# Layer 0's expert products over the served rows only: scatter into slots, multiply, gather by node

### What is the reference?

```python
def _L0_ffn_ref(x, gate_w, experts):        # x: (1, 1250, 512), experts: (8, 512, 512)
    ...
    m = n // e                               # 156
    gates = jnp.einsum('bhnd,hde->bhne', x4, gate_w)
    cg = sinkhorn(gf)
    vals, idx = jax.lax.top_k(jnp.transpose(cg, (0, 2, 1)), m)
    gate_values = (vals > 0.5).astype(x.dtype)
    routed = xf[jnp.arange(h)[:, None, None], idx]
    outputs = jnp.einsum('hmei,eio->hmeo', routed, experts)
    outputs = outputs * gate_values[..., None]
    ...
    def combine(idxf, srcf):
        s = jnp.zeros((N, o_dim), srcf.dtype).at[idxf].add(srcf)
        c = jnp.zeros((N,), srcf.dtype).at[idxf].add(1.0)
        return s / (c + 1.0)[:, None]
...
x = x + _L0_ffn_ref(_layernorm(x, axis=-1)[None], L0_ffn_gate_w, L0_ffn_experts)[0]
```

### What was edited?

Each served node gets a row of a table in DRAM, 156 slots for each expert; nodes that no expert serves go to rows behind them. GpSimd scatters the normalised rows there (10 indirect transfers), one transfer reads the first 1250 rows back, they are transposed and split as before, and each expert multiplies its own 156 slots in two halves of 78 rows. The results are stored in DRAM by ScalarE's queue; GpSimd gathers one row for each node (10 indirect transfers), and VectorE adds it with one weight a node. Both tables are first filled from `xn` during the pick search. `expert_products` only moves, as layer 2 still uses it. The stage also issues the loads of the next two matrices of the ring.

```diff
+        slot_outs = nc.dram_tensor("slot_outs", (NE * CAP + N, D), F32, kind="Internal").ap()
...
-                wt = sbuf(c, "wt", [TP, NT, NE])
+                wt = sbuf(c, "wt", [TP, NT])
...
                 with Stage("dve_chain",) as (block, dve_chain):
+                    @block.sync
+                    def _(sp):
+                        sp.dma_start(rel_table[0:N, :].rearrange("(t p) d -> p t d", p=TP), xn[:]).then_inc(filled, 16)
+                        sp.dma_start(slot_outs[NE * CAP:NE * CAP + N, :].rearrange("(t p) d -> p t d", p=TP), xn[:]).then_inc(filled, 16)
...
+                        link(dve.tensor_tensor_scan(out=tied[:], data0=one_row[:], data1=order[:], initial=0.0,
+                                                    op0=ALU.mult, op1=ALU.add))
+                        dve.scalar_tensor_tensor(out=order[:], in0=tied[:], scalar=first_row[:, 0:1], in1=order[:],
+                                                 op0=ALU.add, op1=ALU.mult)
...
+                with Stage("dve_chain", "place_ready", "rows_in", pool=True) as (block, dve_chain, place_ready, rows_in):
                     @block.vector
                     def _(dve):
...
+                        link(dve.scalar_tensor_tensor(out=row_of[:], in0=spare_row[:], scalar=-1.0, in1=own_slot[:],
+                                                      op0=ALU.add, op1=ALU.add))
+                        dve.sem_inc(place_ready, 1)
...
+                        dve.tensor_tensor(wt[:], gated[:], n_picks[:], ALU.mult)
+
+                    @block.gpsimd
+                    def _(pool):
+                        pool.wait_ge(filled, 32)
+                        pool.wait_ge(place_ready, 1)
+                        for t in range(NT):
+                            pool.indirect_dma_start(rel_table, bass.IndirectOffsetOnAxis(ap=row_of[:, t:t + 1], axis=0),
+                                                    xn[:, t, :], None).then_inc(scattered, 16)
+
+                    @block.sync
+                    def _(sp):
+                        sp.wait_ge(scattered, 16 * NT)
+                        sp.dma_start(xn[:], rel_table[0:N, :].rearrange("(t p) d -> p t d", p=TP)).then_inc(rows_in, 16)
+                        sp.wait_ge(rows_in, 16)
+                transposes(xn, xT, KD)
...
-                def add_expert(dve, t, u, e, i, stored):
-                    return dve.scalar_tensor_tensor(
-                        out=x[:, t, :], in0=bank(u % 4), scalar=wt[:, t, bass.ds(e, 1)], in1=x[:, t, :],
-                        op0=ALU.mult, op1=ALU.add)
-                expert_products(first["L0_exp"], I["L0_ffn_experts"], "vector", add_expert)
+                    @block.sync
+                    def _(sp):
+                        ring.issue(sp, n0 + NE + SLOTS)
+
+                    @block.tensor
+                    def _(pe):
+                        for e in range(NE):
+                            ring.wait(pe, n0 + e)
+                            w = ring.mat(n0 + e)
+                            for u in (2 * e, 2 * e + 1):
+                                if u >= 4:
+                                    pe.wait_ge(bank_drained, u - 3)
+                                for k in range(KD):
+                                    for a, b in PASSES:
+                                        last = pe.matmul(ps[0:half, u % 4, :], xT[:, a, k, half * u:half * (u + 1)], w[:, b, k, :],
+                                                         start=k + a + b == 0, stop=k == KD - 1 and a == 1)
+                                last.then_inc(product_ready, 1)
+
+                    @block.scalar
+                    def _(act):
+                        ring.split_high(act, n0 + SLOTS)
+                        for e in range(NE):
+                            for u in (2 * e, 2 * e + 1):
+                                act.wait_ge(product_ready, u + 1)
+                                if u >= 4:
+                                    act.wait_ge(stored[u % 4], 16 * (u // 4))
+                                act.activation(staging[0:half, u % 4, :], ps[0:half, u % 4, :], ACT.Copy).then_inc(bank_drained, 1)
+                            act.sem_inc(ring.freed[(n0 + e) % SLOTS], 1)
+                            for u in (2 * e, 2 * e + 1):
+                                act.wait_ge(bank_drained, u + 1)
+                                act.dma_start(slot_outs[half * u:half * (u + 1), :], staging[0:half, u % 4, :]
+                                              ).then_inc(stored[u % 4], 16)
+                            ring.split_high(act, min(n0 + e + SLOTS + 1, n0 + NE))
...
+                    @block.vector
+                    def _(dve):
+                        ring.split_low(dve, n0 + NE)
+                ring.used = n0 + NE
+                gate(pool=True)
+                with Stage(pool=True) as (block,):
+                    @block.gpsimd
+                    def _(pool):
+                        for t in range(NT):
+                            pool.indirect_dma_start(xn[:, t, :], None, slot_outs, bass.IndirectOffsetOnAxis(
+                                ap=row_of[:, t:t + 1], axis=0)).then_inc(outs_in[t // (NT // 2)], 16)
+
+                    @block.vector
+                    def _(dve):
+                        for t in range(NT):
+                            if t % (NT // 2) == 0:
+                                dve.wait_ge(outs_in[t // (NT // 2)], 16 * (NT // 2))
+                            dve.scalar_tensor_tensor(out=x[:, t, :], in0=xn[:, t, :], scalar=wt[:, t:t + 1], in1=x[:, t, :],
+                                                     op0=ALU.mult, op1=ALU.add)
```

More of the change, by code:

```diff
@@ L1496, in build, with expert_products, tensor_turn, split_next @@
             c_xs.close()
+            def expert_products(n0, W, evac_on, evac, store=None, extra=None):
+                turns, per = NE // SLOTS, NT * SLOTS
+                with Stage("product_ready", "banks_free", "stored0", "stored1", "stored2", "stored3") as (
+                        block, product_ready, banks_free, *stored):
+                    if extra:
+                        extra(block)
+                    @block.sync
+                    def _(sp):
+                        ring.issue(sp, n0 + 2 * SLOTS)
+                        with sp.Fori(0, turns - 2) as i:
+                            for j in range(SLOTS):
+                                sp.wait_ge(ring.split_done, n0 + SLOTS + j + 1 + SLOTS * i)
+                                sp.dma_start(ring.raw[:, (n0 + j) % SLOTS, :].rearrange("p (k n) -> p k n", k=4),
+                                             W[bass.ds(SLOTS * i + 2 * SLOTS + j, 1)].rearrange(
+                                    "o (k p) n -> p (o k) n", p=128)).then_inc(ring.loaded[(n0 + j) % SLOTS], 16)
+                    def tensor_turn(pe, i):
+                        for j in range(SLOTS):
+                            pe.wait_ge(ring.split_done, n0 + j + 1 + SLOTS * i)
+                            for t in range(NT):
+                                u = NT * j + t
+                                pe.wait_ge(banks_free, per * i + u + 1)
+                                tok_product(pe, bank(u % 4), xT, t, ring.mat(n0 + j), KD).then_inc(product_ready, 1)
+                    @block.tensor
+                    def _(pe):
+                        with pe.Fori(0, turns) as i:
+                            tensor_turn(pe, i)
+                    def split_next(eng, vector, j, i):
+                        n = n0 + SLOTS + j
+                        if vector:
+                            ring.low_of(eng, n, SLOTS * i)
+                        else:
+                            ring.high_of(eng, n, i, 16 * i)
+                    def drain_turn(eng, i, more):
+                        vector = evac_on == "vector"
+                        for j in range(SLOTS):
+                            for t in range(NT):
+                                u = NT * j + t
+                                eng.wait_ge(product_ready, per * i + u + 1)
+                                evac(eng, t, u, SLOTS * i + j, i, stored).then_inc(banks_free, 1)
+                                if store:
+                                    store(eng, t, u, i, stored, banks_free)
+                                if t == 1 and j >= 1 and more:
+                                    split_next(eng, vector, j - 1, i)
+                            eng.sem_inc(ring.freed[(n0 + j) % SLOTS], 1)
+                        if more:
+                            split_next(eng, vector, SLOTS - 1, i)
+                    def drain(eng):
+                        (ring.split_low if evac_on == "vector" else ring.split_high)(eng, n0 + SLOTS)
+                        eng.sem_inc(banks_free, 4)
+                        if store:
+                            for q in stored:
+                                eng.sem_inc(q, 16)
+                        with eng.Fori(0, turns - 1) as i:
+                            drain_turn(eng, i, True)
```

(68 more changed lines are left out.)

### Where does the old version spend its time?

One profiled execution on the slowest core, in us unless ns is written; L12 is line 12 of the kernel. 1 busy time (PEld: TensorE's weight loads), 2 busy tenths in 40 slices (PEclk: granted clock), 3 DMA queues, 4 the chain that ended last, 5 costly groups with the idle time before them and its releaser, 6 DMA issues.

```text
span 4503.0 us, 49069 instructions
## 1 busy us (share of the span) xinstructions
PE 3412.2 (76%) x15904; PEld 1968.6 (44%) x15904; DVE 2211.6 (49%) x3760; ACT 1264.9 (28%) x2625; POOL 1542.5 (34%) x1424
## 2 busy tenths in 40 slices
PE   2856987698854979779987967777853799659994
PEld 1533543354433645545544522223531455336662
DVE  6399988733456344244430055553444212436663
ACT  1301865311110012413211200005121331327772
POOL 1078004477775037775015167770010000020002
PEclk9955995598866989969988999998876898869997
DMA  2000001111110010001026377770021000036664
GB/s 71 5 2 1 1 1 64 67 23 22 22 22 12 28 50 20 20 20 38 29 66 215 130 212 205 205 196 29 19 104 56 5 29 5 0 93 221 222 219 152
DMA packets 179579, 326.35 MB, mean 72 GB/s; under 512 B 44986, under 2 KB 65454, under 8 KB 179042
## 3 DMA queue, kind: packets, MB, share of 16 engines
q1 hardware_dynamic: 95250, 175.93, 11.6%
q0 software_dynamic: 69152, 119.03, 10.3%
q10 hardware_dynamic: 15024, 29.40, 1.8%
HBM read 265.31 MB, written 58.52 MB: 72 GB/s over the span
## 4 chain that ended last, share of the span: by engine, by line
PE 57%; DVE 14%; DMA 9%; POOL 6%; issue 5%; ACT 5%; SPq 2%; DVEq 2%; ACTq 1%; POOLq 0%; PEldq 0%; PEld 0%
PE ps L329 24%; PE ps L338 9%; PE ps L1320 5%; PE ps L2535 4%; PE ps L1445 4%; DMA gathered<-rel_table,index_stage 4%; DMA rel_table<-rel_out 4%; POOL pair_hot L1190 2%; PE ps L2038 2%; PE ps L1380 2%; PE ps L2258 1%; PE ps L325 1%; DVE stats L551 1%; POOL kind_hot L1193 1%; DVE weights_split L148 1%
## 5 line engine op out<-in xcount | busy, mean ns | idle before, releaser
L329 PE MATMUL ps<-weights_split,xT 128*125 128x512 f16 (+1 forms) x3240 | 715.0, 382 | 49.3 <-ACT rel_out L2051 34.1
L329 PEld LDWEIGHTS ps<-weights_split,xT 128*125 128x125 f16 x3240 | 442.8, 140 | 309.9 <-issue 45.6
L771 POOL DMA_INDIRECT edge_table<-record_stage,slot_stage x320 | 403.1, 1260 | 121.9 <-issue 86.3
L2038 PE MATMUL ps<-gathered,weighted_hot 128*125 128x512 f32 x672 | 329.7, 615 | 123.3 <-DMA gathered<-rel_table,index_stage 114.4
L1986 POOL DMA_INDIRECT gathered<-rel_table,index_stage x336 | 327.3, 974 | 207.9 <-DVE index_stage L1995 141.7
L979 POOL DMA_INDIRECT count_stage<-count_table,row_stage x336 | 339.5, 1010 | 126.5 <-issue 92.8
L148 DVE TENSOR_TENSOR weights_split<-weights_in,weights_split 128x2048 f16<-128x2048 f32 (+1 forms) x55 | 123.1, 2250 | 332.4 <-ACT weights_split L135 332.4
L338 PE MATMUL ps<-xT,weights_split 128*128 128x417 f16 (+1 forms) x1296 | 242.7, 351 | 26.8 <-DVEq L268 12.7
L2038 PEld LDWEIGHTS ps<-gathered,weighted_hot 128*125 128x125 f32 x672 | 113.6, 188 | 339.1 <-DVE weighted_hot L2003 164.1
L1320 PE MATMUL ps<-chunk_hot,lane_field 125*128 125x416 f16 x1280 | 229.1, 342 | 18.4 <-DVE lane_field L1292 18.4
L2443 POOL DMA_INDIRECT rel_table<-xn,place x20 | 23.8, 1192 | 618.4 <-SPq L268 612.6
(11 more groups left out here) (508 smaller groups left out, 5868.7 us busy)
## 6 DMA issues: line engine op xcount, KB each, us to landing
weights_in<-in_L_ffn_we SPq DMA_DIRECT2D x68, 1024.0 KB, 5.6
rel_table<-rel_out ACTq DMA_DIRECT2D x80, 250.0 KB
weight_sums<-weight_rows SPq DMA_DIRECT2D x10, 1220.7 KB
weight_parts<-weight_sums POOLq DMA_DIRECT2D x10, 1220.7 KB, 22.8
weights_in<-in_L_ffn_W SPq DMA_DIRECT2D x18, 512.0 KB, 4.6
group_rows<-rel_table SPq DMA_DIRECT2D x17, 512.0 KB, 6.1
pick_table<-group_out ACTq DMA_DIRECT2D x17, 512.0 KB, 5.3
weights_in<-in_L_ffn_experts SPq DMA_DIRECT2D x8, 1024.0 KB, 5.5
```

Source lines behind the costliest of these rows:

```text
L329: last = pe.matmul(dst, srcT[:, a, k, tile_of(t)], w[:, b, k, :], start=start, stop=stop and k == k_blocks - 1 and a == 1)
L771: pool.indirect_dma_start(edge_table, bass.IndirectOffsetOnAxis(ap=slot_stage[:, b, j:j + 1], axis=0), record_stage[:, b, j, :], None).the ...
L2038: last = pe.matmul(bank(s), hot[:, s, j, :], got[:, s, j, :], start=j == 0, stop=j == GJ - 1)
```

### What were the times without the change?

| what | value |
|---|---|
| median of 3 runs | 4499.75 us (4499.28 to 4503.4) |
| profiled execution, its own time | 4504.71 us |
| profiled execution, span of the trace | 4503.0 us |
| mean granted TensorE clock over the span | 0.854 of full |
| TensorE busy over the span | 3412.2 us, 76% |
| VectorE, ScalarE, GpSimd busy | 2211.6, 1264.9, 1542.5 us |
| the pick search and what surrounds it, 1313 to 1414 us | TensorE busy 12.25 us, VectorE 82.00, GpSimd 77.74; granted clock 0.50 |
| the expert products of layer 0, 1414 to 1624 us | TensorE busy 209.68 us in 960 products, VectorE 72.49, GpSimd 18.23; granted clock 0.99 |

### What happened to the run time?

Run time went down by 1.4%.

The changed kernel takes 4442.45 us (median of 4 runs, 4440.7 to 4444.42) against 4501.57 us for the kernel before (4 runs): ratio 0.9864, 95% interval 0.9847 to 0.9881, 59 us less. Its profiled execution spans 4440.7 us, against 4503.0 before.

What follows compares the result with a forecast made beforehand. TensorE was taken as the bound: 209.69 us of products become 42 us within a transfer chain. The stage ends at 1567 instead of 1624; with 2 us of prefetch, 57 to 59 us off 4499.75: 4441 us, between 4420 and 4468.

Steps and rivals of the forecast that it cites:

- The scatter waits for GpSimd, not for the plan: start at 1440: New slot scatter: plan ready at about 1419, but GpSimd issues edge scatters until 1437, so it starts at about 1440.
- ten pitches of 1.50 us: Slot scatter on GpSimd: ten issues take 15 us and the last lands 5.6 us later, at 1461.
- Reading back 2.56 MB takes 14 us, at the rate of the expert loads: Read-back after the slot scatter: 2.56 MB at 1 MB in 5.5 us, about 14 us, ending at 1475.
- Transposes with gates 12 us: Transposes after the read-back: paced by a 0.60 us split per tile, with gates about 12 us, ending at 1487.
- Products 6 us an expert, and 5 us for a cold clock and the last store: Expert products of layer 0: 48 us in all, plus 5 us for cold clock and last store, ending at 1540.
- Gather, adds and gates 27 us: End of the stage: ten gathers 15 us, landing 5, five last adds 4, gates 3, ending at 1567.
- Earlier loading of layer 1's first matrix, perhaps 2 us: After the stage: prefetching layer 1's first weights may give 2 us more.
- The rival, that the two weight slots would not overlap: Expert products: load, splits and products in series, about 15 us each, 120 us total; kernel about 4513 us; slower 0.03.

### Why was the prediction right, and where its terms were not?

The main cause of the 59 us: the experts need 192 products instead of 960. A product of 512 columns costs 0.216 to 0.218 us whether 125 or 78 rows are held, so the products fall from 209.7 to 42.9 us, 167 us, and the transfers that make this possible, with the steps around them, give 107 us back. Repeating each expert's products five times, with all else as changed, put back 163.6 us (4606.07 us) and left the kernel 106.8 us slower than the kernel before (4499.25 us beside it): that is the price. Its items in the trace of the changed kernel are 19 us of waiting for GpSimd, 20.6 of scatter, 23.0 of read-back, 9.8 of transposes, 24.9 of gather and adds, some 6 us more of VectorE's chain, and about 4 us for the last drain and store.

Point by point, the prediction's steps against the trace of the changed kernel:

- *The scatter waits for GpSimd, not for the plan: start at 1440.* Right: places ready at 1420.2, first issue at 1439.45, last data at 1459.6 (1461 foretold). Two small misses offset each other there: the sum counted ten pitches of 1.50 us ahead of the last issue where there are nine, and the last data took 6.63 us to land instead of 5.6. With the last 32 edge transfers put behind it, the scatter started at 1419.76.
- *Reading back 2.56 MB takes 14 us, at the rate of the expert loads.* Wrong, the one step that failed clearly: 23.0 us. The rate was taken from a transfer over 128 partitions; this one spans 125 and moved 111 GB/s at a DMA share (mean busy share of the 16 DMA engines) of 0.30, while the expert loads' 1 MB in 5.5 us is 190 GB/s. Cut into 112 and 13 partitions it took 13.1 us, at 197 GB/s and 0.83. The Trainium skill, DMA: Bandwidth & Descriptors, section Why a DMA increments its semaphore by 16 and not by 1, says that a transfer runs on the largest number of engines up to 16 that divides the slowest dimension of both its sides. By that rule 125 gives an estimate of 5 engines of 16, or 0.31, and the trace agrees with 0.30.
- *Transposes with gates 12 us.* 9.8.
- *Products 6 us an expert, and 5 us for a cold clock and the last store.* Mis-sized: 5.37 us an expert, and no cold clock. The granted clock, 0.50 while TensorE idled, rose during the transposes (0.69 over their stretch) and was 1.00 through the products: 2.4 GHz. First product to end of the last store took 46.9 us instead of 53. The term was not baseless: with the slot scatter put ahead of the last edge transfers, the first two experts ran at 0.86 and took 12.24 us instead of 10.55.
- *Gather, adds and gates 27 us.* 24.9, ending at 1564.2 (1567 foretold).
- *Earlier loading of layer 1's first matrix, perhaps 2 us.* About 1: from the read of the edge table to the first aggregation product 37.8 us, 38.7 before. The load, 9.19 us of the chain before, is off the chain now, but a layer norm on VectorE stands there instead, so little is gained.

So the end of the products and their stores was foretold at 1540 and came at 1539.3 only because the read-back's 9 us too few met 8 us too many in transposes and products. The path and the main cause were right; that 4441 us came within 2 us of 4442.45 is luck, as the terms were not that close.

The rival, that the two weight slots would not overlap and an expert would take 15 us in series, did not come about: an expert took 5.37 us, and TensorE idled 0.2 to 0.3 us between one pair of experts and the next (timeline of TensorE in the changed kernel, in brackets the idle time before):

```profile
1503.27 10.55 PE L1730 MATMUL ps<-weights_split,xT 128*78 128x512 f16 x48 [0.31 <-DVE weights_split L148]
1514.00 10.55 PE L1730 MATMUL ps<-weights_split,xT 128*78 128x512 f16 x48 [0.18 <-DVE weights_split L148]
1524.76 10.55 PE L1730 MATMUL ps<-weights_split,xT 128*78 128x512 f16 x48 [0.20 <-DVE weights_split L148]
```

It was close, though. With half of each product left out TensorE waited 0.5 to 3.5 us at a time for the splits, 10.0 us in all, and the products' stretch fell by 8 of 21 us. With 96 products the ring of weight slots sets the pace of much of the stretch.

The three smaller changes (the slot scatter put first, the read-back cut in two, half of each product left out) took 4433 to 4434 us, 8 to 9 us less than the changed kernel. Single runs differ by up to 19 us in one group of four, so they are judged by the stretch that they change, not by the total.

### What carries over to other kernels?

When work is cut by routing, price the way to the smaller work item by item, and ask first what the queue that carries the new transfers is doing at that moment: here 19 of the new stage's 144 us were spent behind scatters that nobody needed yet. Take a transfer's rate from one of the same shape, not of the same size: 125 partitions and 128 differed by a factor of 1.7, and a cut at 112 gave it back. And when a stage is shortened fivefold, see what ran unseen under it (here the loads and splits of the ring), since it is soon the next bound.

### What did the runs show of the hardware?

- One transfer of 2.56 MB over 125 partitions took 23.0 us at 111 GB/s; as 112 and 13 partitions on the same queue it took 13.1 us at 197 GB/s.
- An issue of GpSimd's indirect scatter takes 1.19 us, at a pitch of 1.49, but 1.9 to 3.2 us when VectorE's weight split, with two operands from on-chip memory, is already running when it begins. One such pair, from the timelines of GpSimd and of VectorE in the run that put the last four sets of edge transfers behind the slot scatter, two answers:

```profile
1493.74 2.95 POOL L772 DMA_INDIRECT edge_table<-record_stage,slot_stage  x1 [0.91 <-POOL record_stage L768]
```

```profile
1493.32 2.29 DVE L148 TENSOR_TENSOR weights_split<-weights_in,weights_split 128x2048 f16<-128x2048 f32 x1 [3.41 <-ACT weights_split L135]
```

The split ended at 1495.61, 1.1 us before the issue did. All six splits of that run met an issue so, and each time the issue ended 1.05 to 1.08 us after the split: it seems to wait for the split and then take about its usual time. The Trainium skill, SBUF — State Buffer, section SBUF: two separate sides, describes a port pair that VectorE and GpSimd hold in turn for a whole instruction, also where a VectorE operation with two inputs in that memory meets a GpSimd operation that reads it. The trace fits it, but no run took the VectorE instruction away.
